# Loads, norm constants, last residual and instruction orders of a two-layer graph kernel

### What does this kernel compute?

```python
h = relu(layernorm(x))                       # x: 32 x 256 x 128
h = x_after_layer_0 = x + gnn0(h)
h = relu(layernorm(x_after_layer_0))
x = x_after_layer_0 + gnn1(h, adj)

def gnn0(x):                                 # x is the normed h
    c = relu(bn1(conv1d(x.T, conv1_w)))      # 1 tap
    c = bn2(conv1d(c, conv2_w, pad=8))       # 17 taps, 128 x 128 each
    x_conv = relu(c + x.T).T
    s = x @ w_se.T + b_se                    # 3 values for a node
    A = exp(-(|s_n|^2 + |s_m|^2 - 2 s_n.s_m)) * adj
    x_nmp = A @ relu(x @ w_msg.T + b_msg)
    gi = concat(x_conv, x_nmp) @ w_ih.T + b_ih
    gh = x @ w_hh.T + b_hh
    r, z = sigmoid(gi_r + gh_r), sigmoid(gi_z + gh_z)
    return (1 - z) * tanh(gi_n + r * gh_n) + z * x

def gnn1(x, adj):
    Xp = x @ W_a;  A = Xp @ Xp.T
    mag = norm(A, axis=2);  A = A / (mag * mag.T)
    att = softmax(where(adj > 0, leaky(A, -0.2), -9e15))
    return elu(att @ x + bias)
```

### What was edited?

The inputs of elements 2 and 3 no longer come one by one behind the conv taps on SyncE's queue: one transfer of 256 KB on ScalarE's queue brings both, between the input of element 1 and the small vectors (batch norm vectors and the weight of the first convolution). Their layer norm moments are taken right at the start on VectorE, and GpSimd makes their deviations in one step. The batch norm constants get a power of their own rather than two columns of that of element 1. Element 3 goes through the gate residual, layer norm and transpose as the others do (`LATE = ()`). GpSimd writes the pads and the distance constants after the deviations, not before. The PSUM banks are dealt out anew, the product for `hn` gets its own bank, first and last matmul of an accumulation are no longer tied to a part, and the lists of all engines are in another order, with some copies and roundings moved between VectorE and ScalarE.

```diff
-LATE = (3,)
+LATE = ()
-X_PARTS = (1, 1, 1, 1)
+X_GROUPS = ((0,), (1,), (2, 3))
...
-            load_x(2)
-            load_x(3)
...
             act.dma_start(x_in[1], x1_in).then_inc(x_loaded[1], 16)
+            act.dma_start(x_all[:, 2:4, :, :], x23).then_inc(x_loaded[2], 16)
             act.dma_start(smalls[:, :], small).then_inc(small_loaded, 16)
...
-            rstd1_(0)
-            rstd1_(1)
-            rstd1_(2)
-            gate_consts()
-            rstd1_(3)
-            late_constants()
+            identity()
+            rstd1_(0)
+            rstd1_(1)
+            norm_power()
+            rstd1_(2)
+            conv_pads()
+            dist_constants()
+            dist_pads()
+            gate_consts()
...
@@ block.vector @@
             norm_vars()
             xn1_(0)
+            stats1(2)
+            stats1(3)
+            aggregates1(2)
+            aggregates1(3)
+            bias_high()
             xn1_(1)
-            norm_consts()
-            split_bias()
-            h_rounded(dve, 0)
-            tap_sums(0)
-            sums_rounded(dve, 0)
-            c1_d(dve, 0)
-            c1_lo(dve, 0)
+            bias_low()
+            norm_scales()
+            norm_means()
+            norm_shifts()
+            xn1_(2)
+            xn1_(3)
+            h_rounded(dve, 1)
+            emb_(0)
+            h_cols(dve, 2)
+            h_rest(dve, 0)
+            c1_d(dve, 0)
+            d_hi(dve, 0)
...
@@ block.tensor @@
-            warm(13, 0)
+            warm(9, 0)
             hT_(0)
-            pe.wait_ge(hT_done[0], 1)
+            conv1(0)
             hT_(1)
-            conv1(0)
+            messages(0)
             conv1(1)
-            messages(0)
+            hT_(2)
             messages(1)
-            conv2_common(0, 0, HH)
-            conv2_common(0, 0, HL)
-            conv2_odd(0, 0, HH)
+            pe.wait_ge(c1_done, 1)
+            hT_(3)
+            conv1(2)
+            messages(2)
+            pe.wait_ge(c1_hi_done, 2)
+            messages(3)
+            conv1(3)
+            pe.wait_ge(msg_done[0], 1)
+            conv2_odd(0, 0, HH, first=True)
...
-            centered_base(3)
-            x1_base(3)
-            x1_share(3)
-            x1_keep(3)
-            centered_share(3)
-            centered_keep(3)
-            row_scale(3)
+            gruT_(3)
+            h2T_(3)
```

More of the change, by code:

```diff
@@ L42, with build @@
 W_MSG, W_A, W_BIAS, NMID = 0, SE_EVEN, SE_EVEN + D, 2 * SE_EVEN + D
[L45 to L59, removed]
-BANK_RROW = (0, 0, 0, 0)
-BANK_PROB = (4, 7, 5, 1, 3, 1, 0, 5)
-BANK_PV = (7, 3, 5, 4, 3, 1, 0, 5)
-def build(nc, x, adj, adj_t, small, mid, att_in, w_taps0, w_taps1, w_taps2, w_taps3, w_gates, out):
+BANK_HT = (0, 1, 3, 0)
+BANK_CONV1 = (0, 1, 3, 0)
+BANK_MSG = (2, 4, 5, 1)
+BANK_SIDES = (6, 3)
+BANK_DIST = (6, 4, 5, 1)
+BANK_NMP = (3, 3, 6, 1)
+BANK_HN = (3, 1, 0, 3)
+BANK_R = (1, 5, 0, 0)
+BANK_ZI = (4, 0, 2, 1)
+BANK_GRU = (6, 6, 0, 5)
+BANK_H2T = (6, 5, 6, 0)
+BANK_XP = (6, 0, 6, 0)
+BANK_SCORE = (6, 1, 0, 3, 6, 3, 0, 5)
+BANK_IMAG = (1, 1, 1, 1)
+BANK_RROW = (0, 0, 0, 0)
+BANK_PROB = (5, 3, 1, 2, 6, 5, 1, 0)
+BANK_PV = (6, 3, 0, 2, 6, 5, 1, 0)
+BANK_COMMON = (3, 6)
+BANK_CONV2 = (2, 2)
+def build(nc, x0, x1_in, x23, adj, adj_t, small, mid, att_in, w_taps0, w_taps1, w_taps2, w_taps3, w_gates, out):
     fp32 = mybir.dt.float32
@@ L108, in build @@
         g_w = sb("g_w", [P, 3, 3 * D])
-        x_in = each("x_in", [P, NT, D])
+        x_all = sb("x_in", [P, B_CORE, NT, D])
+        x_in = [x_all[:, b, :, :] for b in range(B_CORE)]
         adj_in, adjT = two("adj_in", [P, T, N]), two("adjT", [P, T, N])
-        stat1, mv1 = each("stat1", [P, NT, 6]), each("mv1", [P, NT, 2])
-        var1, rstd1 = each("var1", [P, NT + 2]), each("rstd1", [P, NT + 2])
+        stat1, mv1 = each("stat1", [P, NT, 6]), sb("mv1", [P, B_CORE, NT, 2])
+        var1, rstd1 = sb("var1", [P, B_CORE, NT]), sb("rstd1", [P, B_CORE, NT])
         xn1, hT = each("xn1", [P, NT, D]), each("hT", [P, N])
         h_hi, h_lo = each("h_hi", [P, N], f32r), each("h_lo", [P, N], f32r)
-        common, hb = two("common", [P, G, H]), two("hb", [P, G, N])
+        common, hb = two("common", [P, G, H]), each("hb", [P, N])
         c1 = two("c1", [P, G, 1 + N + 1])
@@ L250, in d_lo, with hb_sum, n_rounded @@
                               ALU.subtract).then_inc(d_split[k], 1)
-        def hb_sum(eng, k):
+        def hb_sum(eng, b):
+            k, g = divmod(b, G)
             eng.wait_ge(common_done, k + 1)
[L254 to L257, removed]
+            eng.tensor_tensor(by_parity(hb[b][:, :]), by_parity(hT[b][:, :]),
+                              common[k][:, g, :].unsqueeze(2).broadcast_to([P, H, 2]), ALU.add).then_inc(hb_done, 1)
+        def n_rounded(eng, b):
+            eng.wait_ge(nmp_mm, b + 1)
+            rounded(eng, n_hi[b][:, :], ps_cols(BANK_NMP[b])).then_inc(n_hi_done[b], 1)
         def messages_out(eng, b):
@@ L369, in _, with rstd1_ @@
                 store(b)
[L370 to L371 removed]
+            sp.wait_ge(stored, 16 * B_CORE)
         @block.gpsimd
         def _(pool):
[L375 to L376 removed]
+            def rstd1_(n):
+                of = slice(X_GROUPS[n][0], X_GROUPS[n][-1] + 1)
+                pool.wait_ge(mv1_done, X_GROUPS[n][-1] + 1)
                 pool.wait_ge(eps_made, 1)
[L378 to L379 removed]
+                pool.tensor_tensor(var1[:, of, :], mv1[:, of, :, 1], eps[:, of, :], ALU.add).then_inc(var1_done, 1)
+                pool.wait_ge(var1_done, n + 1)
@@ L414, in late_constants, with identity @@
                 last.then_inc(late_consts, 1)
-            def dist_pads(k):
-                for side in (dl[k], dr[k]):
+            def identity():
+                pool.memset(ident[:, :], 0.0).then_inc(ident_zero, 1)
+                pool.wait_ge(ident_zero, 1)
+                pool.affine_select(out=ident[:, :], in_=ident[:, :], compare_op=ALU.not_equal, fill=1.0,
+                                   base=0, pattern=[[-1, P]], channel_multiplier=1).then_inc(ident_made, 1)
+                pool.memset(eps[:, :, :], LN_EPS).then_inc(eps_made, 1)
+                pool.memset(half[:, :, :], -0.5).then_inc(half_made, 1)
@@ new lines, in conv_pads, with dist_constants @@
+            def conv_pads():
+                for k in range(PAIRS):
+                    pool.memset(c1[k][:, :, 0:N + 2:N + 1], 0.0)
+                    pool.memset(c1_diff[k][:, 1, :, H:H + 1], 0.0)
+                    for padded in (cv_hi[k], cv_lo[k]):
+                        pool.memset(padded[:, :, :, 0:REACH].bitcast(fp32), 0.0)
+                        last = pool.memset(padded[:, :, :, REACH + H:REACH + H + REACH].bitcast(fp32), 0.0)
+                last.then_inc(pads_made, 1)
+            def dist_constants():
+                for k in range(PAIRS):
+                    last = pool.memset(lr[k][:, :, :, :], 0.0)
+                last.then_inc(dist_zero, 1)
+                pool.wait_ge(dist_zero, 1)
+                for k in range(PAIRS):
+                    pool.memset(lr[k][:, :, 1, LR - 4:LR - 2], -0.5)
+                    last = pool.memset(lr[k][:, :, 0, LR - 2:LR], -0.5)
+                last.then_inc(dist_consts, 1)
@@ L418, in dist_pads @@
+            def dist_pads():
+                for side in (*dl, *dr):
                     last = pool.memset(side[:, :].bitcast(fp32), 0.0)
                 last.then_inc(dist_padded, 1)
[L421 to L443, removed]
+            identity()
@@ new lines, in _ @@
+            xn1_(1)
+            bias_low()
[10 more added lines that the diff above has]
+            d_hi(dve, 0)
+            emb_(1)
+            d_lo(dve, 0)
+            tap_sums(3)
+            tap_sums(2)
+            tap_sums(0)
+            tap_sums(1)
+            emb_high(0)
+            emb_(2)
@@ L905, in _ @@
+            even_rest(dve, 1)
+            emb_low(0)
+            c1_lo(dve, 0)
+            square_high(0)
+            sums_rest(dve, 2)
+            sums_rest(dve, 3)
+            odd_rest(dve, 1)
+            square_low(0)
+            emb_(3)
+            sums_rest(dve, 0)
+            gate_rest(dve, 0)
+            emb_high(1)
+            h_rest(dve, 1)
+            sums_rest(dve, 1)
+            even_rest(dve, 0)
+            emb_low(1)
             odd_rest(dve, 0)
-            sums_rest(dve, 3)
@@ L973, in _ @@
             gated(3)
-            scaled(0, 0)
             residual1(2)
             stats2(2)
+            candidate(3)
             aggregates2(2)
+            state_share(3)
+            keep_(3)
+            new_state(dve, 3)
+            xn2_(2)
+            residual1(3)
+            stats2(3)
+            aggregates2(3)
+            scaled(0, 0)
             masked(0, 0)
-            candidate(3)
-            state_share(3)
-            xn2_(2)
-            keep_(3)
             scaled(0, 1)
+            xn2_(3)
@@ L1099, in terms, with conv2_common @@
                 return last
```

(184 more changed lines are left out.)

559 lines of the change are left out of this document (229 added, 330 removed).

### What does the profiler show before the change?

How to read it: one execution, slowest core, us unless ns; L and a number is a source line. 1 busy time by engine, 2 the same in 40 slices (tenths; PEclk the granted TensorE clock), 3 DMA queues, 4 the chain that set the end, 5 groups by cost and what they waited for, 6 DMA issues and landing times.

```text
span 73.1 us, 1642 instructions; the slowest of 8 cores (72.3 to 73.1 us)
## 1 busy us (share of the span) xinstructions
PE 64.9 (89%) x468; PEld 60.3 (82%) x468; DVE 58.6 (80%) x217; ACT 45.1 (62%) x130; POOL 17.2 (23%) x58
## 2 busy tenths in 40 slices
PE   1996498999989999999999999999999999889800
PEld 1994287999879999999999999999999889658600
DVE  0163779989999999959294999897989899999950
ACT  0600399535889948256508353269839899999920
POOL 5995100192730000000000600401122643300000
PEclk9999999999999999999999999999999999999999
DMA  0998999898100000000000000000000000000223
GB/s 7 260 157 268 287 333 317 283 336 266 50 4 0 0 0 4 0 9 0 0 0 0 0 0 9 0 0 0 0 0 4 0 0 9 0 0 0 88 85 114
DMA packets 2888, 5.29 MB, mean 72 GB/s; under 512 B 320, under 2 KB 1728, under 8 KB 2880
## 3 DMA queue, kind: packets, MB, share of 16 engines
q1 hardware_dynamic: 2592, 4.99, 23.2%
q10 hardware_dynamic: 288, 0.20, 0.9%
HBM read 4.66 MB, written 0.52 MB: 71 GB/s over the span
## 4 chain that ended last, share of the span: by engine, by line
PE 68%; DVE 10%; DMA 7%; issue 5%; ACT 3%; POOL 1%; ACTq 1%; DVEq 1%; POOLq 0%
PE bank L1097 24%; DMA smalls<-small_dram 7%; PE bank L1041 6%; PE bank L1039 6%; PE bank L1040 6%; PE bank L1237 5%; PE bank L1090 5%; PE bank L1233 2%; PE bank L1082 2%; POOL rstd L384 1%; PE bank L1050 1%; PE bank L1056 1%; DVE msg L303 1%; DVE xn L868 1%; DVE edge L849 1%
## 5 line engine op out<-in xcount | busy, mean ns | idle before, releaser
L389 POOL TENSOR_TENSOR var<-mv,eps 128x2 f32<-128x2 f32 x4 | 0.9, 218 | 27.2 <-DVE mv L816 27.2
L1045 PE MATMUL bank<-ident 128*128 128x128 f32 x26 | 4.8, 367 | 1.5 <-POOL ident L423 1.5
L1045 PEld LDWEIGHTS bank<-ident 128*128 128x128 f32 x26 | 4.6, 279 | 1.5 <-POOL ident L423 1.5
L1258 PE MATMUL bank<-r_t,raw 128*128 128x128 f32 x32 | 5.3, 292 | 0.3 <-ACT raw L218 0.3
L1097 PE MATMUL bank<-cv_hi,c_wl 128*128 128x256 f32 x34 | 5.4, 289 | 0.0
L1097 PE MATMUL bank<-cv_hi,c_wh 128*128 128x256 f32 x34 | 5.3, 285 | 0.0
L395 POOL TENSOR_TENSOR imag<-mag,half 128x2 f32<-128x2 f32 x4 | 3.1, 775 | 8.9 <-ACT adjT L530 8.9
L1097 PE MATMUL bank<-cv_lo,c_wh 128*128 128x256 f32 x34 | 5.1, 288 | 0.0
L1258 PEld LDWEIGHTS bank<-r_t,raw 128*128 128x128 f32 x32 | 4.1, 190 | 1.1 <-ACT raw L218 0.9
L221 ACT ACTIVATE hT<-bank 128x256 f32<-128x256 f32 x4 | 1.5, 385 | 5.6 <-PE bank L1050 5.5
L1097 PEld LDWEIGHTS bank<-cv_hi,c_wl 128*128 128x128 f32 x34 | 4.6, 189 | 0.1
(11 more groups left out here) (180 smaller groups left out, 230.5 us busy)
## 6 DMA issues: line engine op xcount, KB each, us to landing
adjT<-adj_t_dram SPq DMA_DIRECT2D x2, 512.0 KB, 9.2
adj_in<-adj_dram SPq DMA_DIRECT2D x2, 512.0 KB, 11.9
raw<-w_taps_dram SPq DMA_DIRECT2D x3, 256.0 KB, 6.6
g_w<-w_gates_dram SPq DMA_DIRECT2D x1, 576.0 KB, 9.9
out_dram<-msg SPq DMA_DIRECT2D x4, 128.0 KB, 2.0
x_in<-x_dram SPq DMA_DIRECT2D x3, 128.0 KB, 6.8
raw<-w_taps_dram SPq DMA_DIRECT2D x1, 320.0 KB, 6.0
mids<-mid_dram SPq DMA_DIRECT2D x1, 196.0 KB, 4.6
```

The lines of the kernel that those rows point to most:

```text
L1045: pe.matmul(bank[:, n, 0:P], ident[:, :], ident[:, :], start=True, stop=True)
L1258: last = pe.matmul(bank[:, BANK_PV[NT * b + t], 0:D], probT[b][:, m, t * P:(t + 1) * P], h2b[b][:, m, :], start=(m == 0), stop=(m == NT - 1))
```

### How long did it take before?

| what | before |
|---|---|
| time, median of 3 runs | 75.75 us (75.08 to 76.87) |
| the profiled execution, slowest of 8 cores | span 73.1 us; cores 72.3 to 73.1 us |
| busy share PE, DVE, ACT, POOL | 89%, 80%, 62%, 23% |
| PE in the 6 us up to 6.00, and from 6.00 to 10.00 | 4.47 us (all on the identity), 2.27 us |
| PE from 20.00 to 30.00, 30.00 to 40.00, 40.00 to 50.00 | 9.80, 10.00, 10.00 us |
| DVE in the same three stretches | 9.87, 6.58, 9.66 us |
| chain that ended last | PE 68%, DVE 10%, DMA 7%, issue 5% |
| granted TensorE clock, mean of a core | 0.986 to 1.000 |

### What was predicted before the run?

The prediction took TensorE to bound the kernel from about 11.9 to 62 us, with waits for the start before and VectorE behind. A 1.5 us loss minus 1.2 us gain made plus 0.3 us: 76.0 us, range 74.2 to 77.7 us.

### Did it help?

Run time went up by 6.4%.

The change makes the kernel slower: the time after is 1.064 times that of before (95% interval 1.054 to 1.073). Medians are 80.2 us after and 76.3 us before, side by side; the ratio leaves out the runs in which one die was disturbed. In the profiled executions the slowest core's span grows from 73.1 to 77.9 us, that is by 4.8 us.

A forecast was written before the change was run, and what follows sets the result against it.

The forecast's parts named there:

- the forecast's own two terms: Start of the kernel: a net loss put at 1.5 us; end of the kernel on TensorE: a gain credited at 1.2 us.
- That TensorE bounds the old kernel from 11.9 us on, when the convolution runs, and that the convolution's start hangs on the small vectors: Whole kernel: TensorE bounds from about 11.9 to 62 us; before that, everything of the convolution waits for small vectors at 6.2 us.
- When the small vectors land: Start: 0.42 MB more moves ahead of the small vectors, which at 283 GB/s is 1.5 us.
- That the convolution starts 3.8 us later: Start: 1.5 us of transfer, about 1.5 us of VectorE work, two more normalisations and copies; some 3.8 us later.
- That TensorE fills 2.5 us of the delay with work it needed anyway: Start: transposes, first convolutions and messages of elements 2 and 3 fill about 2.5 us of TensorE's wait.
- That this leaves 1.3 to 1.7 us net: Start: net loss after TensorE's early work on elements 2 and 3, put at 1.3 to 1.7 us.
- That the plain last element gives 1.2 us back: End: two transposes replace 2.9 us of TensorE steps, 2.4 us less; with VectorE busy and a longer chain, 1.2 us credited.
- The strongest way to the other side: Whole kernel: small vectors land nearly as early as before and the saved 2.4 us pass through whole, giving 74.0 us.

### Why was the prediction wrong?

The forecast was 76.0 us, no change to speak of, with a range up to 77.7 us; the kernel became 6.4% slower. The main cause is the start: the transfer of elements 2 and 3 ahead of the small vectors, and lists that want both before the convolution. The convolution's first product comes 7.9 us later, the work done ahead pays back 2.6 us of it and another 1.5 us is moved behind the gates, and the last gate product ends 3.6 us later, of the 4.8 us in all. With the start of the old kernel restored on every engine, time fell from 1.064 to 1.032 times before: about half of the loss, at least, is the start's. The rest, in the new lists from the gates on and the plain last element, was not taken apart; from the last gate to the last score it is 9.8 us rather than 8.6.

Set against the forecast's own two terms, the start cost 5.3 us net (7.9 less 2.6) where 1.5 us was forecast, and all that stands behind it gave back 0.5 us (5.3 less 4.8) where 1.2 us was forecast. So 3.8 of the 4.5 us of error are the start's. This is arithmetic on the two traces; the run with the old start restored shows 2.3 us of it. The parts don't add up: in the old kernel the transfer alone cost 6.7% and the plain last element alone 4.8%, and the whole change costs 6.4%.

**That TensorE bounds the old kernel from 11.9 us on, when the convolution runs, and that the convolution's start hangs on the small vectors: right.** Putting the joint transfer ahead of them in the old kernel, and nothing else, moved the first product of the convolution by 5.1 us and cost 6.7%.

**When the small vectors land: the direction right, the size off by more than double.** The forecast had 0.42 MB more to move first, 1.5 us at 283 GB/s. By the windows, 150 GB/s over 6.2 us (0.93 MB) had moved before when they landed, and 179 GB/s over 10.0 us (1.79 MB) after: 0.86 MB more, and 3.8 us. ScalarE's queue holds 0.455 MB up to their end, so SyncE's moved some 1.3 MB meanwhile, 0.6 MB more than before, where the forecast had counted 0.16 MB. Nor did the bytes flow faster: in the first 6.2 us 115 GB/s moved against 150 before, and 283 GB/s only from then on. The Trainium skill ("DMA: Bandwidth & Descriptors", section "Queues, rings and completion order") says that each DMA engine takes turns between the queues a whole packet of several descriptors at a time; that SyncE's queue moved the larger part is compatible with it, though no run here separates that from other reasons. The landing also spread: VectorE first touches them at 4.7 to 6.2 us over the eight cores before, at 8.6 to 10.0 us after, and the time goes by the slowest.

**That the convolution starts 3.8 us later: the step that failed.** It started 7.9 us later. 3.8 us are the landing alone; the stretch from landing to first product grew from 4.8 to 8.9 us, by 4.1 us, where the forecast had let it grow by 2.3 us. Three things are in it. One was counted: VectorE's statistics and normalisations of elements 2 and 3 ahead of the first pair. Two were not. The first is TensorE's clock. It has nothing to do from 5.7 to 10.7 us on the slowest core. The windows of another core of after, with the small vectors at 8.7 us and TensorE idle from 5.5 to 9.4 us, show what follows:

```profile
6.00:10.00 4.00, 0.60 (x2) 0.29 (x2) 1.33 (x7) 0.00 (x0) 1.41 (x2) 0.82 0.92 280
10.00:15.00 5.00, 4.53 (x17) 3.87 (x17) 4.61 (x20) 2.44 (x6) 4.38 (x24) 0.50 0.97 296
15.00:20.00 5.00, 5.00 (x39) 4.88 (x38) 4.97 (x21) 4.14 (x10) 1.16 (x5) 0.96 0.61 213
```

A granted clock of 0.50 is the lower of the two levels, 1.2 GHz. The slowest core's record says 1.00, but its products have the same doubled durations (1.22 us for two where 0.43 us is usual, partly waiting), so the record seems to miss it. Before did not fall into this: its idle stretches there were no longer than 1 us, and every core was at 1.00 from 10 to 20 us. The Trainium skill ("TensorE: Matmul & The Clock Gate", section "What's actually happening") has the idle array at 1.2 GHz and the busy one at 2.4 GHz, and the trace agrees. Keeping TensorE busy until 9.9 us with more products of the identity in the new kernel brought 1.064 down to 1.047, with the convolution's first product 1.1 us and the last gate product 1.2 us earlier on the slowest core.

The second is a collision. The change lets GpSimd write its pads behind the deviations, and so at the moment when VectorE normalises elements 2 and 3. That instruction by its line, in before (engine, operation and count, then ns at least, median and most, first and last start):

```profile
L680 DVE TENSOR_SCALAR xn<-x_in,mv,rstd x8: 340/344/348, 6.3 to 20.2; 128x128 f32<-128x128 f32 x8
```

The same in after:

```profile
L686 DVE TENSOR_SCALAR xn<-x_in,mv,rstd x8: 340/448/1039, 10.1 to 14.5; 128x128 f32<-128x128 f32 x8
```

And in the new kernel with the small vectors and the norm constants first:

```profile
L686 DVE TENSOR_SCALAR xn<-x_in,mv,rstd x8: 339/618/2120, 5.7 to 13.4; 128x128 f32<-128x128 f32 x8
```

The same 128x128 operation takes 340 ns alone and up to 1039 and 2120 ns while GpSimd writes (its memsets run from 13.1 to 16.6 us in after, beside normalisations from 13.2 to 15.0 us). With the pads written first, in the new kernel with the old start, all eight are back at a mean of 343 ns. The Trainium skill ("SBUF — State Buffer", section "Who interferes with whom") says that this kind of VectorE operation and GpSimd can exclude each other at a shared port, for the whole instruction; the three rows agree that the two hinder each other. The 2120 ns are longer than any one memset beside it (the longest two took 0.98 us together), so that normalisation lost more than one turn. The share of this in after is small, 3.0 us busy for the eight rather than 2.4. The 1.1 us of the clock and these 0.6 us make up about the 1.8 us that the forecast had missed between landing and first product, an estimate from the two sizes.

**That TensorE fills 2.5 us of the delay with work it needed anyway: right,** about 2.6 us. That this leaves 1.3 to 1.7 us net was wrong, since the delay was double: it left 5.3 us.

**That the new lists need only an early start of elements 0 and 1: an assumption left unsaid, and wrong.** With the small vectors ahead of the joint transfer again and so back at 5.6 us, and the norm constants ahead of the statistics, the new kernel still took 1.077 times before. Its convolution waits behind elements 2 and 3, whose input then landed at 9.5 us.

**That the plain last element gives 1.2 us back: wrong in sign where it was tested alone.** The saved products are real (18 fewer, beside the warm-up), and the half of their 2.4 us that the forecast credited was already a discount for VectorE. But in the new kernel TensorE is not what bounds between the gates and the last scores. Before it is busy 8.60 of 8.60 us there with 59 products, after 8.51 of 9.80 us with 42, though 1.5 us of work was moved into this stretch. So it has less to do, and the stretch still grew by 1.2 us. What TensorE waits for stands in VectorE's timeline of after for element 3: residual, statistics, aggregates and normalisation.

```profile
60.77 0.42 DVE L813 SCALAR_TENSOR_TENSOR x<-bank,x_in 128x256 f32<-128x256 f32 x1
61.22 0.49 DVE L834 BATCH_NORM_STATS2 stat<-x 128x6 f32<-128x128 f32 x2
61.74 0.25 DVE L840 BATCH_NORM_AGGREGATE mv<-stat 128x2 f32<-128x6 f32 x2
...
63.37 0.59 DVE L847 TENSOR_SCALAR hn<-x,mv,rstd 128x128 f32<-128x128 f32 x2
```

Behind it, in TensorE's timeline of after, transpose, projection and scores of element 3:

```profile
64.24 0.38 PE L1277 MATMUL bank<-ident,hn 128*128 128x128 f32 x2
...
65.23 0.70 PE L1282 MATMUL bank<-c,mids 128*128 128x256 f32 x2 [0.39 <-ACT c L223]
...
66.41 1.13 PE L1286 MATMUL bank<-z_t 128*128 128x256 f32 x4
```

That is 5.6 us from the start of the residual to that of the last scores, with a hand-over between engines at nearly every step. On the old way it is 3.3 us from the start of the last centred product to theirs, in TensorE's timeline of before:

```profile
58.37 0.60 PE L1209 MATMUL bank<-nn,half_center 128*128 128x256 f32 x2
...
59.67 0.61 PE L1233 MATMUL bank<-c,mids 128*128 128x256 f32 x2
...
61.66 1.03 PE L1237 MATMUL bank<-z_t 128*128 128x256 f32 x4
```

The old kernel paid 2.9 us of TensorE to keep VectorE and GpSimd out of that chain, and gained by it: with the plain way alone the old kernel took 1.048 times as long, in lists made for the other way. How much of the new kernel's 1.2 us in that stretch is the way and how much the order of its tail was not separated.

**The strongest way to the other side** in the forecast had the small vectors land on time and the 2.4 us of saved products pass through whole, for 74.0 us. Neither happened. A loss of over 2% had a chance of 0.28, and a range that ended at 77.7 us didn't allow for a delay of the landing more than twice the estimate.

### What carries over to other kernels?

A small transfer on which everything hangs goes ahead of every large one, on its own queue too: 256 KB ahead of 71 KB cost 3.8 us of landing, not the 0.9 us that its bytes take at 283 GB/s, and it also let TensorE's clock fall to 0.50. An order of lists that wants all inputs before the long work starts must be checked against when the last of them lands; moving one transfer then only exposes the next. And products that look like waste on a full engine may be what keeps a chain short: look at what the chain behind them waits for before taking them out.

### What did the runs show of the hardware?

In the new kernel the granted clock fell to 0.50 on a core whose TensorE had been idle from 5.5 to 9.4 us. It fell in the tail as well, but not on every core: with the plain last element alone in the old kernel, TensorE was busy 3.2 to 3.4 us of 6 on all eight cores, and on two of them the next 4 us were granted 0.57 (spans of 77.2 and 76.8 us), on the other six 1.00 (75.0 to 75.4 us). A VectorE normalisation of 344 ns took up to 2120 ns beside GpSimd's memsets.
